# First expert network: the row norm of a pair taken together with the next pair's output norm

### What is the reference?

```python
x = x + _L0_gnn_ref(_layernorm(x), ...)
x = x + _L0_ffn_ref(_layernorm(x)[None], ...)[0]      # here
x = x + _L1_gnn_ref(_layernorm(x), ...)               # its norm and its x @ W are made here too
x = x + _L1_ffn_ref(_layernorm(x)[None], ...)[0]

def _L0_ffn_ref(x, Wr, br, W1, b1, W2, b2, gamma, beta):
    ...
    h = gelu(einsum('nd,edf->enf', xf, W1) + b1, approximate=False)
    y = einsum('enf,efd->end', h, W2) + b2
    out = einsum('ne,end->nd', w_dense, y).reshape(B, S, D)   # two experts have a weight
    out = _layer_norm(out + x, gamma, beta)
    return out
```

### What was edited?

The row norm of a pair moves one step later. VectorE takes in step s the statistics of the output of pair s-2 and those of the rows of pair s-3 in one block (`statistics`), with one addition of the epsilon and one inverse root over up to four columns. Then come the scores of the first tile, the normed rows of pair s-3, the output norm's two multiplications of pair s-2 and the scores of the second tile. The transposition moves to pair s-3, and projection, scores and the store of the projected rows to pair s-4. The pipeline has one step more at its end, and the loop starts at step 6.

```diff
-    first, last = 4, 2 * FORE
+    first, last = 6, 2 * FORE
...
-    for s in range(last, PAIRS + 3):
+    for s in range(last, PAIRS + 4):
         step(s, s % 2, s // 2)
...
-                    if is_pair(s - 3) and ROWS_AT.get(c - LEAD, PAIR) < tiles_of_pair(s - 3):
-                        project(s - 3, ROWS_AT[c - LEAD])
-                if is_pair(s - 2):
-                    turn(s - 2)
+                    if is_pair(s - 4) and ROWS_AT.get(c - LEAD, PAIR) < tiles_of_pair(s - 4):
+                        project(s - 4, ROWS_AT[c - LEAD])
+                if is_pair(s - 3):
+                    turn(s - 3)
...
+            def statistics(st, o, r, par):
+                outs = [(t, y[:, t, :]) for t in range(tiles_of_pair(o))] if is_pair(o) else []
+                rows = [(PAIR + t, x2[:, 1 - par, t, :]) for t in range(tiles_of_pair(r))] if is_pair(r) else []
+                if outs:
+                    dve.wait_ge(y_added, PAIR * o + len(outs))
+                past_waits(dve, k)
+                for at, v in outs + rows:
+                    st.done(dve.bn_stats(ln.stats[:, at, :], v))
+                st.wait()
+                past_waits(dve, k)
+                for at, _ in outs + rows:
+                    st.done(dve.bn_aggr(ln.mv[:, at, :], ln.stats[:, at, :]))
+                st.wait()
+                used = slice(0 if outs else PAIR, (outs + rows)[-1][0] + 1)
+                st.then(dve.tensor_scalar(ln.var[:, used], ln.mv[:, used, 1], LN_EPS, None, ALU.add))
+                inverse_root(dve, st, ln.var[:, used], ln.rstd[:, used], ln.tmp[:, used])
...
             def step(s, par, half):
-                tiles = tiles_of_pair(s - 3) if is_pair(s - 3) else 0
-                if is_pair(s - 2):
-                    norm_output(s - 2, par, half - 1)
+                o, r, q = s - 2, s - 3, s - 4
+                tiles = tiles_of_pair(q) if is_pair(q) else 0
+                st = Steps(dve, steps, NORMS * o, k)
+                if is_pair(o) or is_pair(r):
+                    statistics(st, o, r, par)
                 if tiles:
-                    scores(s - 3, 0, 1 - par, half - 2 + par)
-                if is_pair(s - 2):
-                    norm_rows(s - 2, par)
+                    scores(q, 0, par, half - 2)
+                if is_pair(r):
+                    norm_rows(st, r, 1 - par)
+                if is_pair(o):
+                    norm_output(st, o, par, half - 1)
+                if st.n and st.n < NORMS:
+                    dve.sem_inc(steps, NORMS - st.n)
...
                 if tiles > 1:
-                    scores(s - 3, 1, 1 - par, half - 2 + par)
+                    scores(q, 1, par, half - 2)
                 if is_pair(s - 1):
                     for t in range(tiles_of_pair(s - 1)):
                         add(s - 1, 1 - par, t)
```

More of the change, by code:

```diff
@@ L1525, in ffn0 @@
         ln = Named()
-        ln.stats, ln.mv = a.sb("fstats", [P, PAIR, 6]), a.sb("fmv", [P, PAIR, 2])
-        ln.var, ln.rstd, ln.tmp = (a.sb(f"f{n}", [P, PAIR]) for n in ("var", "rstd", "tmp"))
+        ln.stats, ln.mv = a.sb("fstats", [P, 2 * PAIR, 6]), a.sb("fmv", [P, 2 * PAIR, 2])
+        ln.var, ln.rstd, ln.tmp = (a.sb(f"f{n}", [P, 2 * PAIR]) for n in ("var", "rstd", "tmp"))
         h_ps = [a.bank(f"fh_ps{i}", PCOLS) for i in range(BANKS)]
@@ L1586, in step @@
                     store_x2(s - 2, par)
-                if is_pair(s - 3):
-                    store_rows(s - 3, 1 - par)
+                if is_pair(s - 4):
+                    store_rows(s - 4, par)
                 if isinstance(s, int) and s == PAIRS - 2:
@@ L1631, in step @@
             def step(s, par, half):
-                if is_pair(s - 3):
-                    pool.wait_ge(row_done, PAIR * (s - 3) + tiles_of_pair(s - 3))
+                if is_pair(s - 4):
+                    pool.wait_ge(row_done, PAIR * (s - 4) + tiles_of_pair(s - 4))
                 if is_pair(s):
@@ L1737, in step @@
                         keep(s, par, half, c)
-                    if is_pair(s - 3) and ROWS_AT.get(c - LEAD, PAIR) < tiles_of_pair(s - 3):
-                        grow(s - 3, ROWS_AT[c - LEAD])
-                if is_pair(s - 2):
-                    keep_turned(s - 2)
+                    if is_pair(s - 4) and ROWS_AT.get(c - LEAD, PAIR) < tiles_of_pair(s - 4):
+                        grow(s - 4, ROWS_AT[c - LEAD])
+                if is_pair(s - 3):
+                    keep_turned(s - 3)
                 if isinstance(s, int) and s == 1:
@@ L1750, in _ @@
         def _(dve):
-            HALF_STEPS = group_norm_steps(PAIR) + 2 * PAIR
-            NPER, RPER = HALF_STEPS + group_norm_steps(PAIR) + PAIR, 3
+            NORMS, RPER = group_norm_steps(2 * PAIR) + 3 * PAIR, 3
             def add(i, par, t):
@@ L1758, in add, with norm_rows, norm_output @@
                 dve.tensor_tensor(y[:, t, :], y_ps[t], res[:, par, t, :], ALU.add).then_inc(y_added, 1)
-            def norm_output(i, par, half):
+            def statistics(st, o, r, par):
[14 more added lines that the diff above has]
+                inverse_root(dve, st, ln.var[:, used], ln.rstd[:, used], ln.tmp[:, used])
+            def norm_rows(st, i, par):
+                if not (isinstance(i, int) and i == 0):
+                    dve.wait_ge(turned, i)
+                for t in range(tiles_of_pair(i)):
+                    at = PAIR + t
+                    st.done(dve.tensor_scalar(xn2[:, t, :], x2[:, par, t, :], ln.mv[:, at, 0:1], ln.rstd[:, at:at + 1],
+                                              ALU.subtract, ALU.mult))
+                st.wait()
+                dve.sem_inc(normed, 1)
+            def norm_output(st, i, par, half):
                 n = tiles_of_pair(i)
-                st = Steps(dve, steps, NPER * i, k)
-                dve.wait_ge(y_added, PAIR * i + n)
-                group_norms(dve, st, k, y, ln, [P] * n)
                 for t in range(n):
@@ L1775, in norm_output @@
                 st.wait()
-                assert n < PAIR or st.n == HALF_STEPS
                 dve.sem_inc(x2_done, 1)
[L1779 to L1790, removed]
             def scores(i, t, par, half):
@@ L1809, in step @@
             def step(s, par, half):
-                tiles = tiles_of_pair(s - 3) if is_pair(s - 3) else 0
-                if is_pair(s - 2):
-                    norm_output(s - 2, par, half - 1)
-                if tiles:
-                    scores(s - 3, 0, 1 - par, half - 2 + par)
-                if is_pair(s - 2):
-                    norm_rows(s - 2, par)
+                o, r, q = s - 2, s - 3, s - 4
[3 more added lines that the diff above has]
+                    statistics(st, o, r, par)
+                if tiles:
+                    scores(q, 0, par, half - 2)
[5 more added lines that the diff above has]
+                    dve.sem_inc(steps, NORMS - st.n)
+                assert st.n <= NORMS, st.n
                 if tiles > 1:
-                    scores(s - 3, 1, 1 - par, half - 2 + par)
+                    scores(q, 1, par, half - 2)
                 if is_pair(s - 1):
```

### What does the profiler show before the change?

How to read it: one execution, slowest core, us unless ns; L and a number is a source line. 1 busy time by engine, 2 the same in 40 slices (tenths; PEclk the granted TensorE clock), 3 DMA queues, 4 the chain that set the end, 5 groups by cost and what they waited for, 6 DMA issues and landing times. The chain is left out here.

```text
span 4535.9 us, 68376 instructions
## 1 busy us (share of the span) xinstructions
PE 3594.7 (79%) x20702; PEld 3091.2 (68%) x20702; DVE 1875.2 (41%) x6475; ACT 1064.4 (23%) x2405; POOL 3081.6 (68%) x3233
## 2 busy tenths in 40 slices
PE   1777887888888888875889778888887878787788
PEld 1766777777777777774778666666666666666667
DVE  6644545455454544543777412222222222222222
ACT  3001111111111111111335112222222222222223
POOL 4777777777777777773222477777777777777771
PEclk7889999999998999997999888998899999999989
DMA  6344555555555555554221664444444444444441
GB/s 201 109 118 126 171 168 175 175 162 178 168 169 174 171 169 172 170 170 133 80 92 60 209 184 124 124 127 124 126 125 127 125 127 125 128 124 127 123 127 43
DMA packets 302410, 638.19 MB, mean 141 GB/s; under 512 B 66947, under 2 KB 142143, under 8 KB 302192
## 3 DMA queue, kind: packets, MB, share of 16 engines
q0 software_dynamic: 150672, 417.16, 32.6%
q1 hardware_dynamic: 80584, 142.91, 9.8%
q10 hardware_dynamic: 70936, 75.36, 5.1%
HBM read 534.13 MB, written 101.06 MB: 140 GB/s over the span
## 5 line engine op out<-in xcount | busy, mean ns | idle before, releaser
L840 POOL DMA_INDIRECT ring<-xn,index x1588 | 1505.1, 948 | 488.7 <-issue 474.0
L2083 POOL DMA_INDIRECT ring<-table,index x1516 | 1442.9, 952 | 483.4 <-issue 454.8
L1016 PE MATMUL bank<-spare,ring 128*128 128x160 f32 x6448 | 1196.5, 328 | 408.3 <-DMA ring<-xn,index 363.3
L1016 PEld LDWEIGHTS bank<-spare,ring 128*128 128x128 f32 x6448 | 1043.2, 211 | 475.3 <-issue 314.0
L1160 DVE TENSOR_TENSOR spare<-spare,bank 128x320 f32 x403 | 196.7, 488 | 957.4 <-PE bank L1016 932.2
L2405 PE MATMUL bank<-ring,acc 128*32 128x264 f32 x3032 | 292.4, 524 | 335.1 <-DMA ring<-table,index 333.6
L2184 ACT ACTIVATE ework<-bank,bn 128x256 f32<-128x256 f32 x800 | 407.8, 560 | 560.9 <-PE bank L2427 379.0
L1133 DVE TENSOR_SCALAR spare<-cell,scal 128x160 f32<-128x160 f32 x1612 | 510.9, 378 | 0.7 <-ACT scal L856 0.7
L905 ACT ACTIVATE fore_hid<-bank,fore_b 128x256 f32<-128x256 f32 x320 | 151.5, 473 | 1294.5 <-PE bank L1067 1169.8
L2405 PEld LDWEIGHTS bank<-ring,acc 128*32 128x32 f32 x3032 | 139.0, 140 | 451.3 <-issue 432.2
L2427 PE MATMUL bank<-acc,e_w 128*128 (+1 forms) x1600 | 397.4, 395 | 4.9 <-ACT acc L2175 1.7
(11 more groups left out here) (338 smaller groups left out, 3118.7 us busy)
## 6 DMA issues: line engine op xcount, KB each, us to landing
fore_w<-in_L_ffn_W SPq DMA_DIRECT2D x82, 512.0 KB, 5.7
fore<-fore_hid SPq DMA_DIRECT2D x80, 512.0 KB
ring<-xn,index POOLq DMA_INDIRECT x1612, 2.8
ring<-table,index POOLq DMA_INDIRECT x1516, 2.8
sums<-acc ACTq DMA_DIRECT2D x101, 132.0 KB, 2.2
hid<-fore SPq DMA_DIRECT2D x20, 512.0 KB, 4.5
counts<-panel ACTq DMA_DIRECT2D x72, 140.0 KB
table<-frow SPq DMA_DIRECT2D x24, 264.0 KB, 3.1
```

Of the source, the lines that this page charges most:

```text
L840: pool.indirect_dma_start(ring[:, m * BT + t, :], None, k.xn_d, bass.IndirectOffsetOnAxis(ap=index[m][:, t:t + 1], axis=0)).then_inc(got[m ...
L1016: ins = pe.matmul(part_of(t, win[q][:, h, :]), ring[:, m * BT + q * QUAD + t, h * P:(h + 1) * P], part_of(t, onehot[:, (q * QUAD + t) % HE ...
L2083: pool.indirect_dma_start(ring[:, par * BT + t, :], None, k.table1_d, bass.IndirectOffsetOnAxis(ap=index[par][:, t:t + 1], axis=0)).then_i ...
```

### How fast was the old version?

| | |
|---|---|
| time, median of 3 runs | 4540.59 us (4539.41 to 4543.26) |
| the profiled execution's own time | 4537.89 us |
| its span in the profile | 4535.9 us |
| TensorE matmuls, busy | 3594.7 us (79%) |
| VectorE, busy | 1875.2 us (41%) |
| ScalarE, busy | 1064.4 us (23%) |
| GpSimd, busy | 3081.6 us (68%) |
| first expert network: scores of the first and of the last tile begin | 2181.9 us, 2536.7 us |

### What was expected?

The prediction took TensorE as the floor of the first expert network's loop, with 28 us idle there. About 24 us won in the loop against 4.5 us for the longer end gave about -20 us: 4521 us, between 4511 and 4531 us.

### Faster or slower?

Change in run time: -0.99%.

The kernel got faster: 4496.03 us (median of 5 runs, 4494.7 to 4497.27) against 4540.75 us for the kernel before (median of 5 runs, 4539.41 to 4543.26). The ratio is 0.9901 with a 95% interval of 0.9887 to 0.9915, so some 45 us are gone, with 39 to 51 us inside the interval. The forecast was 4521 us with a range of 4511 to 4531 us: the direction was right, the gain was more than twice the forecast one.

The account below looks back on a forecast made before the run.

Parts of the forecast that it names:

- the root is on the path: First expert network: the change removes one inverse root and its epsilon addition from each VectorE step, 2.5 us.
- TensorE is the floor: First expert network's loop: VectorE would fall by about 40 us, but TensorE's idle time, about 28 us, limits the gain.
- the waits end: Loop: TensorE's wait at the transposition goes, a little of that at the second projection stays; about 24 us won.
- the loop was said to be all: The change acts only in the first expert network, some 360 us; only its loop and end got terms.
- the size of the loop: Loop, steps 4 to 19: about 24 us won, out of 28 us of TensorE idle time.
- the end, 4.5 us forecast: End of the stage: one step more, last step before 3.7 us, partly paid back by shorter steps, costs about 4.5 us.
- The outcome feared for the other side: Loop: TensorE's waits only move to the additions ending each step; only the end's 4.5 us is left, 4545 us.

### Why the forecast had the side right and less than half of the size

**The main cause.** In the loop of the first expert network VectorE's step was the limit, 14.92 us in even and odd steps alike, and the change takes one chain of twelve short operations (an epsilon addition and an inverse root), 2.5 us, out of each. With the row norm's statistics and that chain put back into a block of their own, all else of the change kept, the kernel took 4539.11 us (before: 4540.97 us), and the loop 237.37 us instead of 207.00 us. Most of what this takes from VectorE's step is the chain: with the rows' epsilon addition and root alone left out of the kernel before, a step without waits for other engines fell to 12.43 us, and with the change it is 11.58 us. After the change TensorE is the limit: an odd step takes 16.03 us and an even one 9.95 us, 25.98 us for both, where the two had taken 29.83 us. TensorE waits 1.3 us in the whole loop, and VectorE is the one that waits, 25.7 us for the exponentials behind the second projections of the odd steps.

**That the root is on the path, and that TensorE is the floor** was forecast and is right. In the last full steps, where TensorE had no idle time, nothing changed: 64.13 us before and after.

**That the waits end because the first scores and the normed rows come ahead of the multiplications** is right too, and weighs more than was thought. With one root and the rows one step later, but the multiplications first, the loop took 226.68 us instead of 207.00 us, about as long as the kernel before took with the rows' root left out (225.56 us). With the rows' root left out and the first scores early, but the rows not a step later, it took 219.30 us. The shorter chain makes room, and the new order and the later rows let TensorE use it.

**The step that failed first: the loop was said to be all.** The forecast had the change act in the first expert network alone, and then summed only this stage's loop and its end. The stage's first three steps had no term, and they gave 10.89 us. It could be read in the trace of the kernel before. This is TensorE's timeline at the end of step 2:

```profile
2159.83 7.07 PE L1669 MATMUL fy_ps<-w,hid 128*128 128x256 f32 x32
2172.79 1.12 PE L1680 MATMUL ft_ps<-ident,fxn 128*128 128x128 f32 x4 [5.89 <-DVEq L1790]
2173.70 5.97 PE L1650 MATMUL fh_ps<-acc,w 128*128 128x256 f32 x16
```

And the same place in the kernel after:

```profile
2163.82 1.89 PE L1669 MATMUL fy_ps<-w,hid 128*128 128x256 f32 x8
2165.54 3.62 PE L1650 MATMUL fh_ps<-acc,w 128*128 128x256 f32 x16
```

Before, step 2 ended with the transposition of the first pair, and TensorE stood 5.89 us until VectorE had both norms of that pair. The first hidden matmuls after it ran slowly, 5.97 us against 3.62 us: the granted clock was 0.50 in their first 3.3 us (1.2 GHz), and 1.00 (2.4 GHz) at the same place after the change. After, step 2 has no transposition. The wait (5.89), the slow matmuls (2.35), the transposition itself (0.91) and the two projections that are no longer in step 3 (2 x 0.89) make 10.93 us. The last two only move to the end of the stage. The later rows alone do this: with two roots and the rows one step later the first steps took 52.93 us and TensorE had no such wait; with the rows' root left out and nothing moved, the wait was still 3.39 us.

**The second: the size of the loop, 24 us forecast and 31.95 us measured.** The floor was taken from TensorE's idle time, 14.0 us in 120, and that understates what can be won. Between the waits the matmuls ran with short gaps and tails that count as busy: a group behind a wait took 1.16 us for 1.05 us, and in two of the 40 us stretches the mean granted clock was 0.96, not 1.00 (eight output matmuls behind a wait took 3.26 and 3.38 us there, elsewhere 1.89 us). A better floor stood in the same trace: a step with hidden matmuls takes 16.03 us in the last full steps, where each of its eight hidden chunks takes 0.86 us, so an even step without them needs some 16.03 - 8 x 0.86 = 9.15 us, and the loop 8 x (16.03 + 9.15) = 201.4 us. By that up to 37.5 us were to be had; measured, the even steps take 9.95 us and the loop 207.00 us. The Trainium skill's page "Perfetto Trace Analysis", section "Identifying the Most-Contended Engine", says that the matmuls' busy share is not a good measure of how close TensorE is to its limit, and judges its headroom by the achieved share of peak arithmetic and by the weight loads' busy share. For the weight loads the traces agree: the loop before had 89.59 of 120 us in their column (75%), the full steps 70.59 of 80 us (88%), the loop after 101.90 of 120 us (85%). Measured against the full steps that left 15% of the loop to be won, by the matmuls' column 12%, and 13% was won.

**The third: the end, 4.5 us forecast and 0.78 us measured.** The last step of before took 3.7 us, and one step more, partly paid back, was priced at 4.5 us; nothing gives the 0.8 us between the two, and the repayment should have made it less. The steps ahead of it repay nearly all: in the end of the stage each VectorE step is a bare chain, and one root less shortens several of them. With the two norms' statistics and roots apart, but the rows one step later, the end took 52.41 us, with the merged ones 43.72 us, so one more step costs 9.5 us against before (42.94 us) and the merging gives back 8.7 us.

The terms as measured: -31.95 in the loop, -10.89 in the first steps, +0.78 at the end, -42.06 us in all, against -24, nothing and +4.5; of the 22.6 us between the two sums 10.9 lie in the first steps, 8.0 in the loop and 3.7 at the end. The outcome feared for the other side, that TensorE's waits only move to the additions, is what happens with two roots (13.8 us of waiting there); in the kernel after it does not occur.

### What carries over to other kernels?

Where two engines pass work back and forth in a loop, as here, the loop's time came out as the longer of the two engines' steps plus whatever wait the order left; to price a shorter chain on one engine, take the other's step time from a stretch in which it never waits, not from its idle share. Merging two chains of short dependent operations by moving one of them to the next iteration removes a whole chain and not a half, because the chain's length was in the number of operations and not in their width (2.5 us over two columns and over four); it also takes the consumer off the producer's heels. Then put first in the shortened step what the other engine waits for, and price the fill and the drain of the pipeline as terms of their own, with their waits read from the trace.

### What did the runs show of the hardware that was not expected?

Where nothing else slows it, the root over four columns costs what the root over two did. Two stretches of VectorE's timeline, in the kernel before from the epsilon addition of a row norm to the normed rows (2306.69 to 2309.18) and in the last steps of the kernel after from the epsilon addition over four columns to the scores behind the root:

```profile
2466.08 0.17 DVE L1773 TENSOR_SCALAR fvar<-fmv 128x4 f32<-128x4 f32 x1
...
2468.58 0.23 DVE L1807 TENSOR_SCALAR fraw<-fp_ps,fm 128x8 f32<-128x8 f32 x1
```

Both take 2.5 us (2468.58 - 2466.08), for twelve operations with twice the columns. The Trainium skill's page "VectorE: DVE Perf Modes", section "Rules for kernel authors", advises for chained operations to make their number small; the 2.5 us in both traces agree.

In the loop the chain that stands right behind the output's statistics is longer than that, 3.5 to 3.7 us over two columns before and 3.1 to 3.2 us over four after, up to the end of the root. GpSimd works at that time, in the kernel before and then in the kernel after:

```profile
2298.95 1.27 POOL L1628 TENSOR_TENSOR fx1b<-fx,beta 128x512 f32<-128x512 f32 x1
2299.17 1.07 DVE L194 TENSOR_SCALAR ftmp<-fvar 128x2 int32<-128x2 int32 x1
```

```profile
2296.65 1.27 POOL L1628 TENSOR_TENSOR fx1b<-fx,beta 128x512 f32<-128x512 f32 x1
2296.99 0.95 DVE L1773 TENSOR_SCALAR fvar<-fmv 128x4 f32<-128x4 f32 x1
```

An operation that takes 0.17 us elsewhere took 1.07 and 0.95 us here, and ended 0.02 us after GpSimd's. So some 1.1 us of VectorE's step of 14.92 us before, and 0.6 us of the 11.58 us after, go by beside GpSimd's additions; no run moved these, and what they would be worth is open.

In the loop TensorE's clock fell behind waits of about 2 us in some steps and not in others. In the kernel that has one root but the output norm's multiplications first, the mean granted clock was 0.59 in the 4 us after such a wait of 2.33 us, most of them at 1.2 GHz and not at 2.4, and 1.00 ahead of the wait; that step took 1.7 us more, as one other of the eight even steps did, and six did not. In the kernel before the clock fell in two even steps too, behind waits of 2.0 us, and there it cost the step nothing: the wait at the transposition that followed was 0.16 us instead of 1.85 us, since VectorE was the limit. In the loop of the kernel after, where it waits 0.2 us at a time, the mean granted clock is 1.00 in each stretch of 40 us. What decides in which step the clock falls was not tried.
